# Relative attention on one core: raw scores in pairs of key tiles on two halves of TensorE's rows

## The chip, the core and the metric

The kernel runs on one core of one Trainium2 chip. A core has TensorE (matrix multiply into PSUM), VectorE, ScalarE, GpSimd and SyncE, each with its own stream of instructions, and 16 DMA engines. They meet only through semaphores. The metric is the device time of one execution in microseconds, and less is better.

## The reference

The whole computation is a mixture of experts, a softmax attention with relative positions, a second attention with a causal mask, and a second mixture of experts, on x of shape (2, 1024, 256). The change lies in the first attention:

```python
def _L0_attn_ref(x, Wq, bq, Wk, bk, Wv, bv, Wo, bo, rel_emb):
    ...
    q = split_heads(lin(x, Wq, bq))          # 16 heads of 16
    k = split_heads(lin(x, Wk, bk))
    v = split_heads(lin(x, Wv, bv))
    ...
    rel = rel_emb[idx]
    qk = jnp.einsum('bhld,bhrd->bhlr', q, k) / np.sqrt(HEAD_DIM)
    qk = qk + jnp.einsum('bhld,lrd->bhlr', q, rel)
    att = jax.nn.softmax(qk, axis=-1)
    out = jnp.einsum('bhlr,bhrd->bhld', att, v)
    ...
    return lin(out, Wo, bo)
```

The score of query l and key r is a product with the key and a product with a row of a table chosen by r - l.

## The kernel before

Values that need more than 16 bits are kept as a high and a low float16 part (HI, LO). A head has D = 16 values; the products high x high, high x low and low x high are laid under each other, so one head needs 48 rows of TensorE and two heads (or two shifted copies of the table) fill RK = 96 rows. `KT` (L1009) holds keys in this form for two heads at a time, `RS` (L903) the table in two forms: one with two shifted copies of three parts (for scores), one with four shifted copies of the high part alone (for raw scores), at the places FOUR.

`relative_attention` (L961) works on NB = 16 query tiles of 128 queries. A query tile has QT = 4 steps of LB = 32 queries; a step has RT = 8 key tiles of 128 keys. One PSUM bank of 512 values holds 16 heads x 32 queries for one key tile. There are 64 steps, n = 0 to 63.

A step n has these parts:

- Raw scores (`raw`, L1056), made one to two steps ahead: 8 matmuls for the keys (`keys`, L1040) and 8 for the table (`table`, L1046), 64 columns each, into one of two banks `rel_max_ps`. VectorE (`take`, L1218) folds the eight tiles into a running maximum `rel_top`. They only serve to find a value to subtract before the exponential.
- `turn` (L1070) transposes the maximum, VectorE reduces it (`peaks`, L1228), `row` (L1078) turns it into one row of negative peaks in partition 96, and ScalarE copies that (`copy_row`, L1150) into row 97 of the query operand `rel_step_q_rel`. So the table's matmul subtracts the peak.
- Scores (`score`, L1063): 8 key matmuls of 64 columns and 16 table matmuls of 32 columns a key tile, 96 and 97 rows, into one of two banks `rel_score_ps`.
- Exponentials: ScalarE writes the high part (L1168) and the full value (L1171), GpSimd the low part (L1186), through a ring of four. For key tile 3 VectorE casts the high part (`cast`, L1233).
- In the last step of a query tile TensorE also makes the outputs (`pv_tile`, L1090, L1102): 32 matmuls of 33 columns a key tile. `norm` (L1238) divides them; its reciprocal (L1244) marks the end of a query tile.

The order is written out by hand in `step` (L1108) for TensorE: before each score tile stands one raw tile of a later step. VectorE has its own order (L1253). Before that, it lays the queries of step n + 2 (`lay`, L1196) in three operations, out of `Q`: one for the key operand with every second head blanked by the mask `half`, one for the table of scores, one for the table of raw scores with the mask `quarter`. All three must be done (`laid`) before the raw scores of that step.

SyncE's queue (L1013) loads `Q`, a ring of QB = 4 query tiles, six transfers of 64 KB each, one for each part; from tile 4 on two more transfers a tile write blank rows into `expert_places`, which a later part of the kernel reads. ScalarE's queue loads the keys of the first batch, SyncE's those of the second. `RelativeRows` (L875) makes the table and the masks earlier, beside the projections.

## Time and profile before

| | us |
|---|---|
| median of 3 timed runs (2023.80, 2026.21, 2026.28) | 2026.21 |
| the profiled execution | 2009.35 |
| its span | 2007.6 |

The page's first part, busy time, share of the span and instructions of each engine (PE is TensorE's matmuls, PEld its weight loads, DVE VectorE, ACT ScalarE, POOL GpSimd):

```profile
PE 1628.3 (81%) x33896; PEld 1385.7 (69%) x33896; DVE 1434.8 (71%) x2925; ACT 1176.1 (59%) x2136; POOL 1150.5 (57%) x993
```

The profiled execution was shorter than the timed ones. Its rows give durations; the time to forecast is that of timed runs. Matmuls are pipelined and their shown ends are modelled, so the spacing of their starts is what to read.

### The profile page before, as it was taken

The page shows a single profiled execution, that of the slowest core. Times are in us where ns is not written, and L with a number is a line of the kernel's source. Part 1 is how long each engine was busy: PE and PEld are TensorE (multiplying, and loading weights), DVE is VectorE, ACT ScalarE, POOL GpSimd, SP SyncE. Part 2 cuts the span into 40 slices and gives each one's busy share as a digit, 9 for nine tenths or more (in the row PEclk, how much of TensorE's full clock was granted, in tenths as well). Part 3 has the DMA queues.
Part 4 walks back from the last instruction along what each step waited for, and adds up shares of the span by engine and source line. Part 5 has one row for each costly group of instructions (what it writes and reads, how often), then busy time and mean ns, then how long its engine had stood idle before and what let it go on. Part 6 is the DMA issues. An engine that isn't in the chain of part 4 may idle for free. (4 is left out here: it accounts for less than half of the span.)

```text
span 2007.6 us, 80344 instructions
## 1 busy us (share of the span) xinstructions
PE 1628.3 (81%) x33896; PEld 1385.7 (69%) x33896; DVE 1434.8 (71%) x2925; ACT 1176.1 (59%) x2136; POOL 1150.5 (57%) x993
## 2 busy tenths in 40 slices
PE   4999648999999999999997435959999998733994
PEld 3555438999999999899997323537767777633993
DVE  5777646777777777777885547958999996783663
ACT  3222314776677677677775335758888885642441
POOL 1222305887788787787886002437777775463554
PEclk7999777998999999999998667979999999965997
DMA  4000165111111111110001100441111112242454
GB/s 121 0 0 0 36 130 84 45 45 44 45 45 45 45 45 45 44 45 4 5 5 50 41 30 18 94 104 53 53 42 63 42 42 62 85 140 80 80 89 90
DMA packets 129278, 107.04 MB, mean 53 GB/s; under 512 B 66241, under 2 KB 116585, under 8 KB 128793
## 3 DMA queue, kind: packets, MB, share of 16 engines
q1 hardware_dynamic: 119892, 90.63, 16.3%
q0 software_dynamic: 8160, 10.38, 3.2%
q8 instruction: 241, 3.95, 0.8%
q10 hardware_dynamic: 932, 1.66, 0.7%
q14 instruction: 53, 0.43, 0.1%
HBM read 57.33 MB, written 46.75 MB: 52 GB/s over the span
## 5 line engine op out<-in xcount | busy, mean ns | idle before, releaser
L1186 POOL TENSOR_TENSOR rel_probs<-rel_prob_full,rel_probs 128x512 f16<-128x512 f32 x512 | 626.0, 1249 | 203.8 <-ACT rel_prob_full L1171 157.7
L1225 DVE TENSOR_TENSOR rel_top<-rel_max_ps,rel_top 128x512 f16<-128x512 f32 x458 | 312.3, 682 | 165.1 <-PE rel_max_ps L1051 164.8
L1168 ACT ACTIVATE rel_probs<-rel_score_ps 128x512 f16<-128x512 f32 x448 | 267.7, 598 | 213.3 <-PE rel_score_ps L1051 207.7
L1171 ACT ACTIVATE rel_prob_full<-rel_score_ps 128x512 f32<-128x512 f32 x512 | 304.2, 594 | 7.3 <-PE rel_score_ps L1051 6.2
L1969 POOL TENSOR_TENSOR heads_probs<-heads_prob_full,heads_probs 128x512 f16<-128x512 f32 (+3 forms) x256 | 248.4, 991 | 104.3 <-DVE heads_probs L2002 64.0
L1051 PE MATMUL rel_score_ps<-rel_step_q_rel,RS 97*128 97x32 f16 x8192 | 288.2, 177 | 3.1 <-issue 2.8
L1043 PE MATMUL rel_max_ps<-rel_step_q_key,KT 96*128 96x64 f16 x4192 | 215.3, 196 | 46.6 <-DVE rel_step_q_rel L1212 38.3
L1051 PEld LDWEIGHTS rel_score_ps<-rel_step_q_rel,RS 97*128 97x128 f16 x8192 | 249.2, 97 | 3.9 <-issue 3.6
L1996 DVE TENSOR_TENSOR heads_biased<-heads_ps,heads_toeplitz 128x512 f32<-128x512 f32 (+3 forms) x384 | 197.6, 541 | 42.6 <-PE heads_ps L1888 41.3
L1051 PE MATMUL rel_max_ps<-rel_step_q_rel,RS 96*128 96x64 f16 x4192 | 216.1, 196 | 7.6 <-issue 7.5
L1043 PE MATMUL rel_score_ps<-rel_step_q_key,KT 96*128 96x64 f16 x4096 | 208.8, 195 | 3.1 <-issue 3.1
L1043 PEld LDWEIGHTS rel_max_ps<-rel_step_q_key,KT 96*128 96x128 f16 x4192 | 161.4, 99 | 59.8 <-issue 26.9
L1051 PEld LDWEIGHTS rel_max_ps<-rel_step_q_rel,RS 96*128 96x128 f16 x4192 | 165.4, 100 | 7.1 <-issue 7.1
L1043 PEld LDWEIGHTS rel_score_ps<-rel_step_q_key,KT 96*128 96x128 f16 x4096 | 159.5, 100 | 4.2 <-issue 4.2
L1886 PE MATMUL heads_ps<-heads_q,causal_KT 128*128 128x512 f16 (+3 forms) x384 | 125.1, 330 | 39.7 <-DVE heads_biased L1996 25.3
L1954 ACT ACTIVATE heads_prob_full<-heads_biased,key_mask 128x512 f32<-128x512 f32 (+3 forms) x256 | 147.1, 586 | 12.8 <-DVE heads_biased L1996 12.8
L1911 PEld LDWEIGHTS heads_pv<-causal_V,heads_probs 128*128 128x128 f16 x2208 | 127.5, 103 | 31.4 <-POOL heads_probs L1969 0.2
L1911 PE MATMUL heads_pv<-causal_V,heads_probs 128*128 128x65 f16 x2208 | 140.0, 194 | 0.1
L1906 PE MATMUL heads_pv<-causal_V,heads_whole_probs 128*128 128x65 f32 x832 | 138.4, 284 | 0.0
L648 POOL TENSOR_TENSOR gate_parts<-gate_prod,gate_parts 128x512 f16<-128x512 f32 x40 | 46.3, 1156 | 154.9 <-ACT gate_parts L639 154.9
L2530 POOL DMA_INDIRECT row_sums<-causal_o x46 | 72.8, 1582 | 84.5 <-DMA row_sums<-causal_o 55.2
L1888 PE MATMUL heads_ps<-heads_q,causal_KT 128*128 128x512 f16 (+3 forms) x384 | 120.8, 328 | 0.0
(373 smaller groups left out, 3294.5 us busy)
## 6 DMA issues: line engine op xcount, KB each, us to landing
expert_places<-blank_row SPq DMA_DIRECT2D x22, 795.0 KB, 7.1
unit_queries<-causal_QT SPq DMA_DIRECT2D x16, 512.0 KB, 4.0
heads_toeplitz<-bias_tables SPq DMA_DIRECT2D x16, 512.0 KB, 4.1
heads_q<-unit_queries SPq DMA_DIRECT2D x32, 256.0 KB, 4.3
causal_KT<-in_L_ffn_W SPq DMA_DIRECT2D x16, 512.0 KB, 3.6
Q<-query_parts SPq DMA_DIRECT2D x96, 64.0 KB, 2.7
causal_o<-expert_places SPq DMA_DIRECT2D x23, 265.0 KB, 2.8
x_rows<-in_x SPq DMA_DIRECT2D x4, 512.0 KB, 5.7
```

What stands on the lines that cost most here:

```text
L1043: nc.tensor.matmul(bank[:, 2 * g * LB:2 * (g + 1) * LB], KT[0:RK, b, g, rt * P:(rt + 1) * P], qk[0:RK, u, 2 * g:2 * g + 2, :], start=(g == ...
L1051: last = nc.tensor.matmul(cols[:, :, j:j + together], RS[0:rows, form, x:x + P], moving[0:rows, u, j // together], start=False, stop=(j == ...
L1168: nc.scalar.activation(probs[:, HI, rt, :, q * LB:(q + 1) * LB], pz[:, rt % 2, :].rearrange("p (h l) -> p h l", l=LB), ACT.Exp)
L1171: nc.scalar.activation(full[:, rt % 4, :], pz[:, rt % 2, :], ACT.Exp).then_inc(full_ready, 1)
L1186: nc.gpsimd.tensor_tensor(probs[:, LO, rt, :, q * LB:(q + 1) * LB], full[:, rt % 4, :].rearrange("p (h l) -> p h l", l=LB), probs[:, HI, r ...
L1225: nc.vector.tensor_tensor(top[:, u % 2, :], pm[:, rt % 2, :], top[:, u % 2, :], ALU.max).then_inc(raw_free, 1)
L1886: nc.tensor.matmul(pz[:, i % 4, 0:w], KT[:, 0, at:at + P], q[:, v, first:first + w], start=True, stop=False)
L1906: last = nc.tensor.matmul(out, whole[:, n_par(v), at:at + P], V32[:, b * RT + j, :], start=(j == 0), stop=(j == t))
L1911: last = nc.tensor.matmul(out, probs[:, n_par(v), y, at:at + P], V[:, b * RT + j, x, :], start=(j == 0 and m == 0), stop=(j == t and m == 2))
L1954: nc.scalar.activation(full[:, m % 4, 0:w], sums[:, i % 4, 0:w], ACT.Exp, bias=side[:, key:key + 1]).then_inc(full_ready, 1)
L1969: nc.gpsimd.tensor_tensor(probs[:, n_par(v), LO, at:at + w], full[:, m % 4, 0:w], probs[:, n_par(v), HI, at:at + w], ALU.subtract).then_in ...
L1996: nc.vector.tensor_tensor(sums[:, i % 4, 0:w], pz[:, i % 4, 0:w], tile[:, v // 2, first - j * P:first - j * P + w], ALU.add).then_inc(sum_ ...
```

## The change

The raw scores of key tiles c and c + 4 are made together. The keys' and the table's operands for them lie on partitions 0 to 63 for the first and 64 to 127 for the second, four groups of 16 rows each, high parts only: four heads at a time against the keys (`KT2`, moving operand 128 columns), four shifted copies of the table (`RS2`). The matmuls alternate between the halves and write two banks; there are three banks of raw scores for two, and the transposed maximum and the peak row now share one bank. A pair stands ahead of every second score tile. The scores keep their form, but read their key operand straight from a loaded ring `QK` in which the other heads' places are blank, so the laying for keys goes; `QK2` is the same for raw scores. Raw queries have their own laying (`lay_raw`) and semaphore. VectorE blanks the rings at the start. A query tile has 28 transfers for 6; the rings are QL = 2 and QB = 3 tiles long; the blank places are written from tile 3 on. Raw scores of steps that don't exist are no longer made.

```diff
@@ RelativeRows
+        self.groups = s.sb("rel_groups", [P, 8], F32)
...
-                sp.dma_start(RS[r:r + D, 0, x:RW], parts[:, hl, 0:2 * S - 1 - l]).then_inc(self.placed, 16)
-        for l, group in enumerate(FOUR):
-            r = group * D
-            x = AHEAD * LB + 1 + l
-            sp.dma_start(RS[r:r + D, 1, x:RW], parts[:, HI, 0:2 * S - 1 - l]).then_inc(self.placed, 16)
+                sp.dma_start(RS[r:r + D, x:RW], parts[:, hl, 0:2 * S - 1 - l]).then_inc(self.placed, 16)
+        for i in range(2):
+            for l in range(4):
+
+                r, x = 64 * i + D * l, AHEAD * LB + 4
+                sp.dma_start(self.RS2[r:r + D, x:RW2], parts[:, HI, 3 + i * S // 2 - l:RW2 + i * S // 2 - AHEAD * LB - 1 - l])\
+                    .then_inc(self.placed, 16)
...
-QB = 4
+QL, QB = 2, 3
...
-        pm = s.banks("max_ps", 2)
+        pm = s.banks("max_ps", 3)
+        pt = s.banks("turn_ps", 1)
...
-        pt = s.banks("turn_ps", 1)
-        ptop = s.banks("top_ps", 1, F16)
+
+        ptop = pt[:, 0, :].bitcast(F16)
+        prow = pt[RK:RK + 1, 0, :]
...
+        LOADS = 16 * 28
...
+                for i in range(2):
+                    for hh in range(4):
+                        r = 64 * i + D * hh
+                        engine.dma_start(KT2[r:r + D, b], kd[HI, :, b * S + i * S // 2:b * S + (i + 1) * S // 2].rearrange(
+                            "(g f d) t -> f d g t", f=4, d=D)[hh]).then_inc(key_loaded[b], 16)
...
                     if m >= QB:
-                        sp.wait_ge(laid, QT * (m - QB + 1))
-                    at, tok = m % QB * P, m * P
+                        sp.wait_ge(keyed, QT * (m - QB + 1))
+                    else:
+                        sp.wait_ge(blank, 2 * (m + 1))
+                    if m >= QL:
+                        sp.wait_ge(laid, QT * (m - QL + 1))
+                        sp.wait_ge(raw_laid, QT * (m - QL + 1))
+                    lay_at, at, tok = m % QL * P, m % QB * P, m * P
+                    of = lambda hl: qd[hl, :, tok:tok + P].rearrange("(h d) t -> d h t", d=D)
+                    for r in range(8):
+                        sp.dma_start(Q2[r * D:(r + 1) * D, :, lay_at:lay_at + P], of(HI)).then_inc(q_loaded, 16)
+                        sp.dma_start(QK2[r * D:(r + 1) * D, r % 4::4, at:at + P], of(HI)[:, r % 4::4, :]).then_inc(q_loaded, 16)
                     for r in range(6):
-                        sp.dma_start(Q[r * D:(r + 1) * D, :, at:at + P], qd[QPARTS[r % 3], :, tok:tok + P].rearrange(
-                            "(h d) t -> d h t", d=D)).then_inc(q_loaded, 16)
+                        sp.dma_start(Q[r * D:(r + 1) * D, :, lay_at:lay_at + P], of(QPARTS[r % 3])).then_inc(q_loaded, 16)
+                        sp.dma_start(QK[r * D:(r + 1) * D, r // 3::2, at:at + P], of(QPARTS[r % 3])[:, r // 3::2, :])\
+                            .then_inc(q_loaded, 16)
...
+                def raw(n, c):
+
+                    u, b = n % 2, n // STEPS
+                    at = LB * (n % (QT * QB))
+                    first = RT * n + 2 * c
+                    if c == 0:
+                        pe.wait_ge(raw_laid, n + 1)
+                    if first >= 2:
+
+                        pe.wait_ge(raw_free, first - 1)
+                    banks = [pm[:, (first + i) % 3, :] for i in range(2)]
+                    for g in range(NH // 4):
+                        for i in range(2):
+                            rows = slice(64 * i, 64 * i + 64)
+                            nc.tensor.matmul(banks[i][:, 4 * g * LB:4 * (g + 1) * LB], KT2[rows, b, g, c * P:(c + 1) * P],
+                                             QK2[rows, 4 * g:4 * g + 4, at:at + LB], start=(g == 0), stop=False)
+                    for j in range(0, LB, 4):
+                        x = place(n, c, j)
+                        for i in range(2):
+                            rows = slice(64 * i, 64 * i + 64)
+                            last = nc.tensor.matmul(banks[i].rearrange("p (h l) -> p h l", l=LB)[:, :, j:j + 4],
+                                                    RS2[rows, x:x + P], q4[rows, u, j // 4],
+                                                    start=False, stop=(j == LB - 4))
+                            if j == LB - 4:
+                                last.then_inc(raw_ready, 1)
...
+                                                QK[0:RK, 2 * g:2 * g + 2, at:at + LB], start=(g == 0), stop=False)
+                    if rt == RT - 1:
+                        last.then_inc(keyed, 1)
...
+                    if n + 1 < N:
+                        raw(n + 1, 2)
+                    score(n, 0)
+                    score(n, 1)
+                    if n + 1 < N:
+                        raw(n + 1, 3)
+                    score(n, 2)
+                    score(n, 3)
+                    if n + 2 < N:
+                        raw(n + 2, 0)
+                    out(0)
+                    score(n, 4)
+                    if n + 1 < N:
+                        turn(n + 1)
+                    out(1)
+                    score(n, 5)
+                    out(2)
+                    if n + 2 < N:
+                        raw(n + 2, 1)
+                    if n + 1 < N:
+                        row(n + 1)
+                    score(n, 6)
+                    out(3)
+                    score(n, 7)
+                    out(4, 5, 6, 7)
...
-                            if rt == 6:
-                                copy_row(n + 1, (q + 1) % QT)
+                            if rt == 5 and n + 1 < N:
+                                copy_row(n + 1)
...
+                for m in range(QB):
+                    nc.vector.memset(QK2[:, :, m * P:(m + 1) * P], 0.0).then_inc(blank, 1)
+                    nc.vector.memset(QK[:, :, m * P:(m + 1) * P], 0.0).then_inc(blank, 1)
...
+                    if n + 1 < N:
+                        take(n + 1, 4, 5)
+                    if n + 2 < N:
+                        lay_raw(n + 2)
+                    if n + 1 < N:
+                        take(n + 1, 6, 7)
+                    if before is not None:
+                        norm(before, 3 * before)
+                    if n + 2 < N:
+                        take(n + 2, 0, 1)
+                    if n + 1 < N:
+                        peaks(n + 1)
+                    for rt in CAST:
+                        cast(n, u, rt)
+                    if n + 2 < N:
+                        take(n + 2, 2, 3)
+                        lay(n + 2)
```

## Rows read from the trace of the kernel before

**Rows 1.** Windows: us, busy PE, PEld, DVE, ACT, POOL (count), clock, DMA share, GB/s.
```profile
418.80:909.15 490.35, 462.78 (x15680) 450.38 (x15676) 364.92 (x561) 348.33 (x640) 391.51 (x321) 0.97 0.16 46
909.15:1049.30 140.15, 135.21 (x4710) 131.87 (x4707) 111.45 (x169) 104.34 (x193) 117.53 (x97) 1.00 0.02 5
```

**Rows 2.** Timeline, VectorE's reciprocals: start us, duration us, engine, line, operation, count, [idle before].
```profile
909.15 0.25 DVE L1244 RECIPROCAL rel_inv<-rel_pv_ps 128x16 f32<-128x16 f32 x1
...
1049.32 0.25 DVE L1244 RECIPROCAL rel_inv<-rel_pv_ps 128x16 f32<-128x16 f32 x1
```

**Rows 3.** Timeline, TensorE, one raw tile and one score tile at full clock.
```profile
972.69 0.39 PE L1043 MATMUL rel_max_ps<-rel_step_q_key,KT 96*128 96x64 f16 x8
...
972.92 0.40 PE L1051 MATMUL rel_max_ps<-rel_step_q_rel,RS 96*128 96x64 f16 x8
...
973.15 0.40 PE L1043 MATMUL rel_score_ps<-rel_step_q_key,KT 96*128 96x64 f16 x8
...
973.39 0.56 PE L1051 MATMUL rel_score_ps<-rel_step_q_rel,RS 97*128 97x32 f16 x16
...
973.79 0.39 PE L1043 MATMUL rel_max_ps<-rel_step_q_key,KT 96*128 96x64 f16 x8
```

**Rows 4.** Timeline, GpSimd, after the outputs and in the step behind.
```profile
416.48 3.93 POOL L1186 TENSOR_TENSOR rel_probs<-rel_prob_full,rel_probs 128x512 f16<-128x512 f32 x3 [3.17 <-ACT rel_prob_full L1171]
...
421.71 9.86 POOL L1186 TENSOR_TENSOR rel_probs<-rel_prob_full,rel_probs 128x512 f16<-128x512 f32 x8 [1.30 <-DVE rel_probs L1235]
```

**Rows 5.** Timeline, TensorE, around the peak row.
```profile
480.97 0.56 PE L1051 MATMUL rel_score_ps<-rel_step_q_rel,RS 97*128 97x32 f16 x16
...
481.46 0.38 PE L1081 MATMUL rel_turn_ps<-minus_ident,rel_peak 128*1 128x128 f16 x4
...
481.77 0.41 PE L1043 MATMUL rel_max_ps<-rel_step_q_key,KT 96*128 96x64 f16 x8
```

**Rows 6.** Groups by line, 300 to 1250 us: count, busy us, mean ns, idle before.
```profile
L1043 PEld LDWEIGHTS rel_max_ps<-rel_step_q_key,KT 96*128 96x128 f16 x4176 | 160.4, 99 | 38.0 <-DVE rel_step_q_rel L1212 20.0 <-DVE rel_top L1222 7.0 <-issue 5.1
```

**Rows 7.** Timeline, TensorE, at the start of a step's fifth raw tile.
```profile
930.02 0.41 PE L1043 MATMUL rel_max_ps<-rel_step_q_key,KT 96*128 96x64 f16 x8 [0.60 <-DVE rel_step_q_rel L1212]
```

**Rows 8.** Groups by line, the same stretch, VectorE.
```profile
L1206 DVE TENSOR_TENSOR rel_step_q_key<-Q,half 96x512 f16<-96x512 f16 x64 | 62.8, 982 | 0.0
...
L1235 DVE CAST rel_probs<-rel_prob_full 128x512 f16<-128x512 f32 x64 | 49.4, 772 | 0.0
...
L1230 DVE TENSOR_REDUCE rel_peak<-rel_top_ps 128x4 f16<-128x512 f16 x65 | 44.3, 681 | 6.7 <-PE rel_top_ps L1074 6.7
```

**Rows 9.** Timeline, TensorE, a stall in its own stream.
```profile
540.79 0.53 PE L1043 MATMUL rel_score_ps<-rel_step_q_key,KT 96*128 96x64 f16 x7 [2.77 <-issue]
```

**Rows 10.** Windows, the stretch around it.
```profile
536.00:548.00 12.00, 9.23 (x241) 8.99 (x238) 6.86 (x11) 6.08 (x13) 8.71 (x7) 0.72 0.26 74
```

**Rows 11.** Timeline, TensorE, one raw tile at half clock.
```profile
490.43 0.59 PE L1043 MATMUL rel_max_ps<-rel_step_q_key,KT 96*128 96x64 f16 x8
...
491.25 0.61 PE L1043 MATMUL rel_score_ps<-rel_step_q_key,KT 96*128 96x64 f16 x8
```

**Rows 12.** Timeline, SyncE's queue and VectorE at the stage's start.
```profile
278.51 20.81 SPq L1023 DMA_DIRECT2D Q<-query_parts  x12
...
296.64 0.69 DVE L1206 TENSOR_TENSOR rel_step_q_key<-Q,half 96x512 f16<-96x512 f16 x1 [18.41 <-DMA Q<-query_parts]
```

**Rows 13.** Windows, the stage's start and a later load of queries.
```profile
278.00:297.00 19.00, 0.00 (x0) 0.00 (x0) 0.58 (x2) 0.00 (x0) 0.00 (x0) 0.58 0.92 104
...
382.00:388.00 6.00, 5.39 (x181) 5.14 (x178) 5.40 (x9) 4.42 (x9) 5.64 (x6) 1.00 0.31 69
```

**Rows 14.** DMA queues, 278 to 297 us: packets, MB, share of 16 engines.
```profile
q10 hardware_dynamic: 864, 1.57, 66.8%
q1 hardware_dynamic: 1632, 0.39, 25.2%
```

**Rows 15.** Timeline, SyncE's queue, a later load of queries.
```profile
382.77 4.19 SPq L1023 DMA_DIRECT2D Q<-query_parts  x6
```

236 lines of the change are left out of this document (94 added, 142 removed).

## The prediction

> **What bounds the kernel now.** I read the page's engine totals first, then cut the span into stretches, then went into the stretch that the diff touches. Relative attention runs from the first score at about 311 us to the last output at 1092 us, 39% of the span. In its last three undisturbed query tiles TensorE is busy 135.2 of 140.2 us, VectorE 111.5, GpSimd 117.5, ScalarE 104.3 [rows 1]: TensorE sets the pace, but GpSimd is not far behind. One query tile (four steps) ends every 46.7 us: the reciprocals at 909.15 and 1049.32 us are three tiles apart [rows 2]. Ten tiles from 418.80 to 909.15 us took 49.0 us each; there the granted clock was 0.97, not 1.00 [rows 1]. The other 61% of the span is not touched.
>
> Inside a step I looked for the spacing of starts, since the modelled ends overlap. At the full clock a raw tile is 8 key matmuls and 8 table matmuls of 64 columns: 972.69 to 972.92 and on to 973.15 us, 0.23 each, 0.46 us in all, 28.8 ns a matmul. A score tile is 0.24 for its 8 key matmuls and 0.40 for 16 table matmuls of 32 columns, 25 ns each: half the columns save only 3.8 ns [rows 3]. So there is a least spacing of about 25 ns, and that decides much below. GpSimd needs 9.86 us for the 8 tiles of a step, 1.23 each; in a query tile it stands idle 3.17 us after the outputs and 1.30 us for a cast of VectorE [rows 4].
>
> **The change, part by part.**
>
> *The raw scores.* Before, two raw tiles are 32 matmuls in 0.92 us. After, a pair is 8 key matmuls of 128 columns and 16 table matmuls of 64 columns, on rows 0-63 and 64-127 in turn. No row of before shows two halves of the rows at work together, so I bound it. If the halves overlap wholly, a pair streams 4 x 128 + 8 x 64 = 1024 columns; at 64 columns in 28.8 ns less its small fixed part, about 27 ns [rows 3], that is 0.43 us. If they don't overlap, it is 8 x 55 ns for the keys and 16 x 28.8 for the table, 0.90 us. If they overlap but no two matmuls start closer than the 25 to 26 ns of the score tiles, the keys stay at 0.23 us and the table takes 16 x 26 = 0.42: 0.65 us. I take 0.65, since the 25 ns are measured on just such pairs of load and matmul.
>
> By the Trainium skill, "TensorE: Matmul & The Clock Gate", Part 3 on row and column tiling, matmuls on different row groups start about 4 ns apart. That would make the 0.43 us, and the sum would fall as in the first rival. The same page, in "Wait — 56ns, not 53.3ns?", says starts never come closer than about 25 ns however few the columns; the 25 ns of the score tiles agree. No run here shows yet which of the two holds for row halves.
>
> *Going into and out of the halves.* The peak row (`row`, L1078) writes one partition out of 96, a narrow slice of the array, between two full-width groups, so it is the nearest thing to a change of form. The 16 table matmuls before it start at 480.97 and should be done issuing after 0.40 us, at 481.37; the row starts at 481.46. Its four 128-column matmuls should take 4 x 55 = 0.22 us; the next group starts 0.31 later [rows 5]. So 0.09 goes in and 0.09 out, 0.18 together. Between 0 and 0.58 (twice a whole weight load, 99 ns [rows 6], and the last matmul's length, 0.39 less 7 x 0.029 = 0.19 us [rows 3]) I take 0.17 a pair. A pair then costs 0.82 against 0.92, 0.10 less; with 16 pairs a query tile, 1.6 us less.
>
> The Trainium skill, "TensorEngine Tiling (Array Packing)", Key Properties, speaks against the change: "Mode switching requires drain". The 0.09 us either side of the row agree in kind with it.
>
> *Waits.* At the start of two steps in each query tile TensorE waits 0.60 us for the third laying-out of queries [rows 7], because the raw scores of n+2 read it. The change lays raw queries apart and earlier: 1.2 us a query tile goes. The laying for keys (0.98 us, 64 times, [rows 8]) leaves VectorE. What is late next is the order on VectorE: peaks (0.68), cast (0.77) [rows 8] and the take of tile 2 stand between `row` and the first raw pair of the next step, while TensorE has only two score tiles (1.28) to do. I put 0.7 us a query tile for new waits of this kind, between 0 and 2. Net: 46.7 - 1.6 - 1.2 + 0.7 = 44.6 us, 2.1 less; times 16, -34 us.
>
> *GpSimd as a floor.* With one VectorE laying less beside it I expect its tile at 1.21 instead of 1.23 (an estimate). 32 x 1.21 = 38.7, plus the idle 3.2 after the outputs and 1.3 for the cast [rows 4], is 43.2 us: just under 44.6, so it caps anything better.
>
> *Half clock.* After a stall of 2.77 us for "issue" [rows 9] TensorE runs on with the clock at 0.72 in the 12 us around it [rows 10]; such places follow the writing of blank places. There a raw tile takes 0.82 us (490.43 to 491.25) [rows 11], a pair 1.64; the new pair, streaming at 1.2 GHz, about 0.86 + 0.17. Some 50 us of the stage run so, about three steps: 3 x 4 x 0.5 more than counted = -6 us. The writes stay (13 batches for 12), so the stalls stay.
>
> *Start.* Before, VectorE waits 18.4 us for the first queries [rows 12] while 6 query and 6 key transfers keep the DMA engines 92% busy [rows 13]. Queries cost 0.252 x 19 x 16 / 1632 = 47 ns of one engine a packet, keys 0.668 x 19 x 16 / 864 = 235 ns a 2 KB packet [rows 14]. After, the first tile is 28 transfers with 4864 packets for 1536, and the keys get 8 more transfers (512 packets of 1 KB, at half the key price 120 ns). That is 4864 x 47 + 512 x 120 + 768 x 235 ns = 470 engine-us for 253; over 16 engines at 0.92, 32 us for 17. Uncontended queries ran at 0.31 x 6 x 16 / 1536 = 19 ns a packet [rows 13], which gives 23 us. So +6 to +15, and I take +10. The two blank fills ahead of it, 2048 values a partition each, are at most 4 x 0.68 = 2.7 us each by the reduction of 512 values [rows 8]; the keys move meanwhile, so they cost nothing more. The waits `blank` and `keyed` stand at the head of SyncE's queue, and behind them stand the loads, the second keys and the blank places. Later loads have more than four steps (over 40 us) for 28 issues; six took 4.19 us in steady state [rows 15], so 20 us: hidden.
>
> *End and edges.* Steps 62 and 63 no longer compute raw tiles of steps that don't exist: 12 x 0.46 plus turn and row, 6 us, of which some 2 lie beside GpSimd or were counted already: -4. `RelativeRows` gets four more transfers and loses eight selects on GpSimd, beside projections: 0.
>
> **Sum.** -34 - 6 + 10 - 4 = -34 us. On the profiled execution (2009.35 us, span 2007.6) it gives 1975. The three timed runs have their median at 2026.21, 17 us above it, and the time asked for is like theirs: 2026.2 - 34 = 1992 us. Its own range is 1975 to 2015.
>
> **The rivals.**
> - *Full overlap, no 25 ns spacing* (17%). A pair is 0.43 + 0.17 = 0.60: 5.1 us less a query tile on TensorE. GpSimd's floor stops it at 43.2: -3.5 x 16 = -56, -8 at half clock, +10, -4: 1968 us. For it: different rows and different banks. Against: 25 ns at half the columns.
> - *The halves don't overlap* (16%): the change doesn't do what it says. Its place is the raw pair, the price 0.90 + 0.17 against 0.92, +2.4 us of TensorE in each query tile; less 0.5 of waits, +30 in all, +6 from start and end: 2062 us. It decides as soon as a pair takes over about 0.95 us.
> - *A full drain at each change of form* (8%), 0.29 us twice: a pair is 1.23, +5 us a query tile less 1 of waits, +64 us, +6 from start and end: 2096 us. Against it: the 0.09 us at the row.
> - *Query loads fall behind* (7%): at the start an issue took 20.81 / 12 = 1.7 us [rows 12]. If that held, 28 would take 48 us, more than a query tile; 1.3 x 12 = +16 over the tiles with writes, -8 over the other four, +6: 2040 us.
> - *The gain is given back* (7%): VectorE's order and GpSimd hold the step near 10 us, and the first load eats the rest: 2026 us.
>
> **How the numbers follow.** The forecast has 45%. Faster: 45 + 17 = 62%. Slower: 16 + 8 + 7 = 31%. Within 0.2% (4 us, about what a measurement can tell from no change): 7%. The range reaches from the first rival to the second, and leaves out the full drain (8%) and the far sides of those two (some 12%): 1962 to 2062 us.
>
> **What would show it.** A raw pair's starts in the timeline: 24 matmuls in 0.65 us with 0.09 either side (0.43: first rival; 0.90: second). Reciprocals 44.6 us apart at full clock. No wait for the laying at a step's start, a new short one for a take. VectorE's first wait for the queries near 28 us. I would be wrong if the pair's own time or the change of form is off by 0.1 us, since that is 26 us over 256 pairs.

## The result, and the profile after

| | us |
|---|---|
| changed kernel, median of 4 timed runs | 2014.3 (2012.18 to 2017.84) |
| kernel before, beside it | 2025.99 (2023.8 to 2026.28) |
| ratio, 95% interval | 0.9948 [0.9922, 0.9973] |
| profiled execution after, its span | 2017.84, 2016.0 |

The change makes the kernel 11.7 us faster, between 5 and 16 by the interval. The forecast was 34 us, to 1992: the direction was right, the size three times too large.

The page of the kernel after, engine totals (columns as in the table of before):

```profile
span 2016.0 us, 76123 instructions
...
PE 1569.0 (78%) x31648; PEld 1291.5 (64%) x31648; DVE 1420.0 (70%) x2850; ACT 1161.7 (58%) x2135; POOL 1112.3 (55%) x984
```

TensorE has 59 us less to do than before (1628.3), and yet this profiled execution is 8.5 us longer than the profiled one of before, which had been 17 us under its own timed runs. So totals don't tell the story here. Timeline of the kernel after, TensorE, a raw pair between two score tiles at full clock; it answers [rows 3]:

```profile
974.27 0.41 PE L1093 MATMUL rel_score_ps<-QK,KT 96*128 96x64 f16 x8
974.52 0.56 PE L1100 MATMUL rel_score_ps<-rel_step_q_rel,RS 97*128 97x32 f16 x16
975.01 0.40 PE L1072 MATMUL rel_max_ps<-QK,KT 64*128 64x128 f16 x8
975.24 0.40 PE L1078 MATMUL rel_max_ps<-rel_raw_q_rel,RS 64*128 64x64 f16 x16
975.57 0.41 PE L1093 MATMUL rel_score_ps<-QK,KT 96*128 96x64 f16 x8
```

The 16 table matmuls of the score start at 974.52 and are issued after 0.40 us, at 974.92. The pair starts at 975.01 (0.09 to go in), its keys take 0.23 us, its table 0.33 with the 0.09 of going out. The trace's single starts bear the split out: the two matmuls of the two halves start 3 ns apart, the next two 29 ns later, and from the last of them (975.447) to the next group (975.570) it is 0.12 us, 0.09 more than one spacing. All of it is 0.65 us where the two raw tiles of before took 0.92. So TensorE is relieved of 16 x 0.27 = 4.3 us a query tile.

The tile is not 4.3 us shorter. Timeline of the kernel after, VectorE's reciprocals of the first query tile, of the fifteenth and of the last; they answer [rows 2]:

```profile
381.01 0.25 DVE L1274 RECIPROCAL rel_inv<-rel_pv_ps 128x16 f32<-128x16 f32 x1
...
1057.76 0.25 DVE L1274 RECIPROCAL rel_inv<-rel_pv_ps 128x16 f32<-128x16 f32 x1
...
1097.78 0.26 DVE L1274 RECIPROCAL rel_inv<-rel_pv_ps 128x16 f32<-128x16 f32 x1 [9.24 <-PE rel_pv_ps L1131]
```

Fourteen tiles take 676.8 us, 48.3 each. Before, the same fourteen (372.07 to 1049.32) took 48.4. The best tiles, those with no stall in them, take 45.5 us for 46.7: 1.2 less, not 4.3.

Two things eat it. The first shows in the steps without outputs. Timelines of the kernel after, GpSimd and then VectorE in the step from 978 to 988 us; the last field is the idle time before and its releaser; they answer [rows 4]:

```profile
978.32 9.41 POOL L1219 TENSOR_TENSOR rel_probs<-rel_prob_full,rel_probs 128x512 f16<-128x512 f32 x8 [0.36 <-DVE rel_probs L1265]
988.09 9.40 POOL L1219 TENSOR_TENSOR rel_probs<-rel_prob_full,rel_probs 128x512 f16<-128x512 f32 x8 [0.36 <-DVE rel_probs L1265]
```

```profile
978.16 1.47 DVE L1255 TENSOR_TENSOR rel_top<-rel_max_ps,rel_top 128x512 f16<-128x512 f32 x2
979.55 1.51 DVE L1243 TENSOR_TENSOR rel_step_q_rel<-Q,half 96x512 f16<-96x512 f16 x1
...
982.29 1.07 DVE L1235 TENSOR_TENSOR rel_raw_q_rel<-Q,quarter 128x512 f16<-128x512 f16 x1
...
986.76 1.25 DVE L1265 CAST rel_probs<-rel_prob_full 128x512 f16<-128x512 f32 x1
987.94 1.47 DVE L1255 TENSOR_TENSOR rel_top<-rel_max_ps,rel_top 128x512 f16<-128x512 f32 x2
```

The step is 978.32 to 988.09, 9.77 us, and that is GpSimd's eight low parts (9.41) and its wait for the cast (0.36). VectorE has next to no idle time in the step either. TensorE, with its 4.3 us free, waits for the two of them.

The second is a stall of TensorE, not seen so often before. Timeline of the kernel after, SyncE's queue and TensorE, and windows of 2 us of the same stretch (columns as in [rows 1]); they answer [rows 9, 10]:

```profile
513.92 2.02 SPq L1046 DMA_DIRECT2D expert_places<-blank_row  x2
```

```profile
523.82 1.63 PE L1131 MATMUL rel_pv_ps<-V,rel_probs 128*128 128x33 f16 x51 [3.34 <-issue]
```

```profile
516.00:518.00 2.00, 2.00 (x73) 1.88 (x70) 1.82 (x3) 1.47 (x3) 1.77 (x2) 1.00 1.04 345
518.00:520.00 2.00, 2.00 (x85) 2.00 (x82) 0.23 (x1) 1.29 (x3) 1.42 (x2) 1.00 1.10 296
520.00:522.00 2.00, 0.48 (x20) 0.38 (x15) 0.00 (x0) 0.00 (x0) 0.89 (x1) 0.99 0.75 164
522.00:524.00 2.00, 0.18 (x6) 0.18 (x7) 0.00 (x0) 0.00 (x0) 0.00 (x0) 0.50 0.03 4
524.00:526.00 2.00, 2.00 (x67) 1.96 (x66) 0.00 (x0) 0.00 (x0) 0.00 (x0) 0.50 0.03 8
526.00:528.00 2.00, 2.00 (x61) 1.91 (x56) 1.44 (x3) 0.57 (x2) 0.00 (x0) 0.50 0.00 0
```

The tile's blank places are two transfers of 795 KB each. They land some 7 us after their issue and fill all DMA engines for some 5 us at up to 345 GB/s. At their end TensorE stands 3.34 us with nothing that the profile shows as awaited ("issue"), and then runs on at half clock to about 528 us. Behind the first reciprocal eleven query tiles after have such a stall of 1 us or more; the profiled execution of before has four. Of the stretch from 300 to 1100 us, 110 us are at half clock, for 70 before.

What TensorE waits for there can be read from the DMA queues. Queue 8 ("instruction") carries packets of 16 KB, one every 4.0 us (median); their number fell from 241 to 223 when TensorE's instructions fell from 67,792 to 63,296, so they are taken for TensorE's instruction stream. DMA queues of the kernel after from 515 to 521 us, in the burst, where there is no such packet, and from 521 to 523, behind it (packets, MB, share of 16 engines):

```profile
q1 hardware_dynamic: 1494, 1.54, 91.3%
```

```profile
q1 hardware_dynamic: 98, 0.09, 21.5%
q8 instruction: 1, 0.02, 3.2%
```

One instruction packet landed at 514.99 us and the next, 7.4 us behind it, at 522.34; TensorE resumes at 523.82. All eleven stalls end 1.3 to 1.6 us after such a packet has landed, and so do the four of before (1.4 to 1.6). The late packet takes 1.0 us, no longer than the others, so it started late. This is how a TensorE looks that runs out of instructions while data fills the DMA engines.

Loads do it too. The longest stall of the stage, 8.13 us up to 346.39, stands where no blank places are written: the keys of the second batch are being loaded, windows 334 to 342 us have a DMA share of 1.08 to 1.09 at only 123 GB/s, and no instruction packet starts between 330.79 and 343.56. Before, the same place costs 5.58 us (up to 318.70).

### The profile page after: what moved, and what is told of

Read it like the earlier page. It is cut to its first block and busy times, and to the rows that moved or that the text cites. A ratio compares the mean times of both kernels' runs of the same rounds, so it can differ in the third digit from the quotient of the medians.

```text
span 2016.0 us, 76123 instructions
## 1 busy us (share of the span) xinstructions
PE 1569.0 (78%) x31648; PEld 1291.5 (64%) x31648; DVE 1420.0 (70%) x2850; ACT 1161.7 (58%) x2135; POOL 1112.3 (55%) x984
## 5 line engine op out<-in xcount | busy, mean ns | idle before, releaser
L1219 POOL TENSOR_TENSOR rel_probs<-rel_prob_full,rel_probs 128x512 f16<-128x512 f32 x512 | 597.1, 1196 | 239.3 <-ACT rel_prob_full L1204 172.0
L1255 DVE TENSOR_TENSOR rel_top<-rel_max_ps,rel_top 128x512 f16<-128x512 f32 x448 | 307.8, 687 | 168.7 <-PE rel_max_ps L1078 141.0
L1093 PE MATMUL rel_score_ps<-QK,KT 96*128 96x64 f16 x4096 | 214.9, 198 | 16.4 <-ACT rel_prob_full L1204 4.0
L1093 PEld LDWEIGHTS rel_score_ps<-QK,KT 96*128 96x128 f16 x4096 | 159.0, 100 | 42.7 <-issue 14.4
L1072 PE MATMUL rel_max_ps<-QK,KT 64*128 64x128 f16 x2048 | 109.0, 229 | 63.4 <-DVE rel_raw_q_rel L1235 33.6
L1945 PEld LDWEIGHTS heads_pv<-causal_V,heads_probs 128*128 128x128 f16 x2208 | 127.6, 103 | 31.2 <-POOL heads_probs L2003 0.2
L1131 PE MATMUL rel_pv_ps<-V,rel_probs 128*128 128x33 f16 x4096 | 121.9, 179 | 27.9 <-issue 22.1
L1131 PEld LDWEIGHTS rel_pv_ps<-V,rel_probs 128*128 128x128 f16 x4096 | 112.5, 97 | 31.8 <-issue 23.7
L1940 PEld LDWEIGHTS heads_pv<-causal_V,heads_whole_probs 128*128 128x128 f32 x832 | 115.9, 192 | 0.0
```

What stands on the lines that cost most here:

```text
L1093: last = nc.tensor.matmul(bank[:, 2 * g * LB:2 * (g + 1) * LB], KT[0:RK, b, g, rt * P:(rt + 1) * P], QK[0:RK, 2 * g:2 * g + 2, at:at + LB] ...
L1131: last = nc.tensor.matmul(pv[:, h // 8, (h % 8) * 33:(h % 8 + 1) * 33], probs[:, hl, rt, h, :], V[:, b * RT + rt, h, :], start=(rt == 0 an ...
L1219: nc.gpsimd.tensor_tensor(probs[:, LO, rt, :, q * LB:(q + 1) * LB], full[:, rt % 4, :].rearrange("p (h l) -> p h l", l=LB), probs[:, HI, r ...
L1255: nc.vector.tensor_tensor(top[:, n % 2, :], pm[:, at % 3, :], top[:, n % 2, :], ALU.max).then_inc(raw_free, 1)
L1940: last = nc.tensor.matmul(out, whole[:, n_par(v), at:at + P], V32[:, b * RT + j, :], start=(j == 0), stop=(j == t))
L1945: last = nc.tensor.matmul(out, probs[:, n_par(v), y, at:at + P], V[:, b * RT + j, x, :], start=(j == 0 and m == 0), stop=(j == t and m == 2))
```

## The experiments

The profiled execution of before was 17 us under its timed ones, timed runs of it on one chip lie up to 21 us apart (2002.49 to 2023.29), and its median ran from 2009 to 2026 us from one chip to the next. A difference between medians of different chips is therefore soft, and so is one of ratios to before. The runs below lean on pairs of kernels and on the spacing of reciprocals in the traces (from the first to the fifteenth of the sixteen, fourteen tiles, where nothing else is said).

**The writes last.** The loop that writes blank places is moved behind all loads, in the kernel after and in the kernel before:

```diff
-                    if m >= QB:
-                        first, last = ((m - QB + i) * (NSLOT // ROWS) // (NB - QB) for i in range(2))
...
+                for m in range(QB, NB):
+                    first, last = ((m - QB + i) * (NSLOT // ROWS) // (NB - QB) for i in range(2))
...
                 sp.wait_ge(q_loaded, LOADS * NB)
```

> The kernel after with the 26 writes of blank places issued behind the last load of queries instead of two behind each tile's load. Theory A (a burst of these writes starves TensorE's own instruction stream; the stall brings half clock): without them the query tiles up to about the thirteenth come every 45.5 us at full clock with no stall of over 1 us, where the kernel after has 48.3 on average; the last two tiles get worse. Net 10 to 25 us faster than the kernel after, 1990 to 2004 us. Theory B (the 28 query loads of a tile cause the stalls): tiles stay near 48.3 and stalls of 2 to 3 us remain in most tiles; total within 5 us of 2014.

> The kernel before with the same move of the writes: the control. Theory A: tiles at 46.7 us in all but the last, 1995 to 2015 us. Theory B: the six loads of a tile cause the stalls, total within 5 us of 2026. If A holds for both, the difference between this and the run above is what the pairs of halves are worth without stalls: 1.2 us a tile, some 19 us, less 9 for the start.

After: 2013.98 us (0.9961 [0.9946, 0.9975] of before at 2021.67). Before: 2025.77 (1.0022 [1.0004, 1.0040]). Neither gains in sum, where theory A expected 10 us or more of each, but the trace shows where the stalls went. Eleven tiles of the kernel after, 426.39 to 929.77 us, take 45.8 us each with no "issue" stall over 0.65 us; the two beside which all writes now stand (the thirteenth and fourteenth spacing) take 52 and 70.5. In the kernel before, ten tiles with no writes take 47.1, the two beside the writes 72.8 and 59. So with no writes beside it a tile gains 1.3 us by the change. Windows of the kernel after with its writes last, columns as above:

```profile
426.40:929.80 503.40, 461.43 (x15848) 425.47 (x15845) 402.17 (x574) 373.20 (x705) 410.75 (x353) 0.99 0.14 32
975.00:1040.00 65.00, 44.56 (x1149) 41.26 (x1147) 29.94 (x49) 30.33 (x57) 31.66 (x28) 0.66 1.09 256
```

Without the writes the granted clock is 0.99; under them it is 0.66, and TensorE is idle a third of the time. The stalls follow the writes wherever they are put: nine of 1.9 to 2.9 us in the kernel after, each again ended by an instruction packet (1.3 to 1.5 us behind its landing).

**The writes by step.** The same blank places, in four pieces a query tile instead of one, each held back until the laying of one more step is done:

```diff
-                        first, last = ((m - QB + i) * (NSLOT // ROWS) // (NB - QB) for i in range(2))
+                        for s in range(QT):
+                            if s:
+                                sp.wait_ge(laid, QT * (m - QL + 1) + s)
+                            first, last = ((QT * (m - QB) + s + i) * (NSLOT // ROWS) // (QT * (NB - QB)) for i in range(2))
...
```

> The kernel after with each tile's writes cut into four pieces, held apart by the laying of queries of each step. Theory A: a piece of about 370 KB is over in some 1.2 us, before TensorE's stream runs dry, so stalls over 1 us vanish nearly everywhere: tiles near 45.5 to 46 us, total 1975 to 1990 us. If it is the amount written and not the length of a burst that counts, the stalls are cut in smaller ones and the total stays within 5 us of 2014.

> The kernel before with its writes in four pieces a tile. Theory A: tiles at 46.7 us, total 1995 to 2005 us. If the amount counts: 2026 within 5. Against the run above it tells what the change is worth when neither stalls: 8 to 15 us for it.

After: 1992.42 us (0.9851 [0.9829, 0.9873]), 21.9 us less than the changed kernel on another chip, and some 20 by the ratios to before. Before: 1996.85 (0.9874 [0.9853, 0.9895]), 24.8 less than the kernel before in the same batch. Both gain about what theory A expected (1975 to 1990 and 1995 to 2005 us), the kernel after a little less, and the rival, no change, is out. Windows from the first to the fifteenth reciprocal, the kernel after with writes by step, then the kernel before with them:

```profile
378.70:1031.60 652.90, 588.78 (x20154) 541.91 (x20151) 510.46 (x729) 475.39 (x897) 522.42 (x449) 0.99 0.23 59
```

```profile
366.80:1035.00 668.20, 637.38 (x21959) 618.24 (x21956) 518.19 (x785) 486.88 (x896) 548.54 (x449) 1.00 0.13 38
```

The clock is 0.99 and 1.00, and no stall of either is over 1.2 us in this stretch. Now the change can be read without the stalls: 46.6 us a tile for 47.7, so 1.1 less over fourteen tiles (-15); the first reciprocal 11.9 us later (366.78 to 378.67); the last tile 2.4 shorter. That is -5.9 us in the trace and -4.4 in the medians. TensorE's busy time fell by 48.6 us in the stretch, the stretch by 15.3: two thirds of what the halves save are lost here.

**The halves in turn.** To the kernel of the last pair (after): all of the first half's matmuls, then all of the second's, instead of alternating.

```diff
-                    for g in range(NH // 4):
-                        for i in range(2):
+                    for i in range(2):
+                        for g in range(NH // 4):
...
-                    for j in range(0, LB, 4):
-                        for i in range(2):
+                    for i in range(2):
+                        for j in range(0, LB, 4):
```

> The kernel after with its writes by step (1992.4 us), and in each pair all key matmuls of the first half, then all of the second, then the table's the same way, so two neighbours never lie on different rows. Theory (the halves overlap and TensorE had 0.65 us for a pair, going in and out included): the pair grows to about 1.0 us, 0.35 x 16 = 5.6 us of TensorE a query tile; GpSimd's pace hides most, the tile ends at 47 to 48 for 46.6 us, total 2000 to 2020 us. Rival (the order of the two halves doesn't matter): pair and total unchanged within 5 us.

2017.49 us (2002.25 to 2029.89; 1.0010 [0.9976, 1.0044] of before at 2014.88), 25 us more than with alternating halves, which ran on another chip. Timeline of it, TensorE, one pair:

```profile
822.10 0.41 PE L1075 MATMUL rel_max_ps<-QK,KT 64*128 64x128 f16 x8
822.33 0.53 PE L1081 MATMUL rel_max_ps<-rel_raw_q_rel,RS 64*128 64x64 f16 x16
822.79 0.41 PE L1096 MATMUL rel_score_ps<-QK,KT 96*128 96x64 f16 x8
```

A pair takes 0.69 us from its start to the next group where the alternating one takes 0.56. Its keys still take 0.23 us, so four matmuls on one half and then four on the other overlap as well as in alternation. Only the table, eight and eight, grows, from 0.33 to 0.46. Both are far less than the 0.90 of no overlap. That the halves work at the same time is shown; the order of issue costs the pair 0.13 us, a third of what was expected.

The 0.13 us are 2.1 us of TensorE a query tile, and the tiles became 1.7 us longer (48.3 for 46.6). But the one is not the other. Windows of the same trace, five tiles (641.28 to 873.05) and the three tiles ahead of them:

```profile
641.30:872.90 231.60, 216.70 (x7211) 202.12 (x7207) 182.29 (x261) 169.22 (x321) 187.25 (x161) 1.00 0.25 64
485.70:641.30 155.60, 150.46 (x4328) 142.07 (x4325) 99.09 (x158) 101.74 (x194) 111.69 (x97) 0.77 0.21 56
```

At full clock five tiles take 46.4 us each, no more than with alternating halves: TensorE's 2.1 us are hidden, since TensorE does not bound. The three tiles at a clock of 0.77 take 51.8 each. Between the first and the fifteenth reciprocal the trace has 126 us of half clock for 14 with alternating halves, in five stretches of 24 us and a short one, and no stall over 1 us beside them. So the tiles' loss is the clock. Why it fell more often here stays open. The expected 2000 to 2020 us was met by another mechanism than the one expected.

**More loads.** The kernel before with writes by step, and 22 more loads a query tile into a spare buffer, as many and as large as those that the change adds.

```diff
...
+                    for r in range(8):
+                        sp.dma_start(more[r * D:(r + 1) * D, :, 0, :], of(HI)).then_inc(more_loaded, 16)
+                        sp.dma_start(more[r * D:(r + 1) * D, r % 4::4, 1, :], of(HI)[:, r % 4::4, :]).then_inc(more_loaded, 16)
+                    for r in range(6):
+                        sp.dma_start(more[r * D:(r + 1) * D, r // 3::2, 2, :], of(QPARTS[r % 3])[:, r // 3::2, :]).then_inc(more_loaded, 16)
```

> The kernel before with its writes by step (1996.9 us), and 22 more transfers of queries a tile, those that the change adds, into a place that nobody reads. Theory A (only bursts of large writes starve TensorE; loads of 256-byte packets cause stalls under 1 us): total 1997 to 2007 us. Rival (the loads are the price that the change pays all along): 2012 us or more, with half clock in most tiles.

2007.67 us (0.9974 [0.9953, 0.9996]), 10.8 over the same kernel without them on another chip, and 20 by the ratios to before. That is between what theory A and the rival expected. In the traces the first reciprocal comes 7.1 us later (373.86), a tile takes 48.1 us for 47.7, and the last reciprocal comes 11.9 us later. The rival's sign, half clock in most tiles, is absent: there is none between the first and the fifteenth reciprocal. So the loads cost 7 us at the start and 0.3 us a tile after it. At the start VectorE's wait for its first queries hardly grows here (18.7 us for 17.8, the extra loads stand behind its own), but TensorE has two "issue" stalls, of 4.18 and 3.63 us, for one of 4.98.

**A quarter off GpSimd.** Low parts for 12 of the 16 heads; the low parts of the other four are left at zero, so a part of the computation is left out. In the kernel after with writes by step (twice, on two chips), and in the kernel before with them.

```diff
-                pool.sem_inc(lo_ready, 4)
+                pool.memset(probs[:, LO, :, 12:16, :], 0.0).then_inc(lo_ready, 4)
...
-                            nc.gpsimd.tensor_tensor(probs[:, LO, rt, :, q * LB:(q + 1) * LB],
...
+                            nc.gpsimd.tensor_tensor(probs[:, LO, rt, 0:12, q * LB:(q + 1) * LB],
...
```

> The kernel after with its writes by step, and GpSimd makes the low parts of the probabilities for 12 of 16 heads only (the other four heads' low parts are zero, so their outputs are a little coarser). GpSimd's time a key tile falls from 1.18 to about 0.9 us. Theory (steps without outputs are held at 9.8 us by GpSimd and its wait for VectorE's cast): such a step falls to 8.6 to 9.2 us, total 1955 to 1975 us. Rival (VectorE's order of takes, peaks, cast and laying holds the step): 9.5 us or more a step, total within 10 us of 1992.

> Edit: the kernel before with the writes spread by step (e4), and GpSimd makes the low parts of the weights for 12 of the 16 heads only (the low parts of the last four are left at zero, so a part of the computation is left out). Theory (GpSimd caps what the change gains: before the change TensorE binds at some 46.7 us a tile and GpSimd is close behind; after it GpSimd binds): the kernel before gains much less from this than the changed one did (30 us): about 5 to 12 us, to 1985 to 1992 us, and set against the changed kernel with the same cut (1962 us) the change is then worth 23 to 30 us, which is near what the forecast gave it. Rival (the changed kernel gained from lighter VectorE-GpSimd traffic that the kernel before would gain from as well, and the change is small whatever GpSimd does): the kernel before gains 20 us or more too, to 1977 us or less.

> Edit: the changed kernel with the writes spread by step and low parts for 12 of the 16 heads (the same edit as in e7), once more beside the same cut in the kernel before, on the same chip. Theory: 1955 to 1968 us as in the earlier batch, 23 to 30 us under the kernel before with the same cut. Rival: within 10 us of it.

After: 1962.03 us (0.9769 [0.9730, 0.9809]), and 1960.87 on the second chip (0.9742 [0.9710, 0.9774]). Before: 1979.85 there (0.9843 [0.9812, 0.9874]). Side by side the change is now worth 19.0 us. That is short of the 23 to 30 expected and well over the rival's 10. The kernel before lies under the 1985 to 1992 us that were expected of it. How much the cut gave it the medians leave open: 17.0 us against the same kernel without the cut on another chip, which is near the rival's 20, but 6 us by the ratios (0.9874 to 0.9843). For the kernel after it is 30 and 32 us, and 16 and 22 by the ratios (0.9851 to 0.9769 and 0.9742). The traces of the stage decide: the last reciprocal moves by 30.2 and 31.2 us in the kernel after and by 10.4 in the kernel before. The kernel after falls from 46.6 to 44.5 and 44.6 us a tile, the kernel before from 47.7 to 47.1. So the same cut is worth 2.0 us a tile after the change and 0.6 before it, and with it the change is worth 2.5 us a tile for 1.1 without. What GpSimd does, with what it does to VectorE (below), bounds the changed kernel and hardly the one before. With the cut GpSimd no longer holds the step: in the trace of the second chip it works 7.45 us of 9.09 (481.00 to 490.09) and waits 1.64 for the cast, and VectorE for its part stands 1.05 us for raw scores of TensorE.

VectorE changes too, though none of its work was touched. Timeline of the kernel after with three quarters, second chip, VectorE in a step without outputs:

```profile
489.93 1.48 DVE L1258 TENSOR_TENSOR rel_top<-rel_max_ps,rel_top 128x512 f16<-128x512 f32 x2
491.32 1.01 DVE L1246 TENSOR_TENSOR rel_step_q_rel<-Q,half 96x512 f16<-96x512 f16 x1
...
493.56 0.59 DVE L1238 TENSOR_TENSOR rel_raw_q_rel<-Q,quarter 128x512 f16<-128x512 f16 x1
```

The laying for scores takes 1.01 us for 1.51, the raw laying 0.59 for 1.07, the cast (480.50 us in the same trace) 0.42 for 1.25. The takes, which read PSUM, stay at 1.48 for two. The kernel after shows the same without any edit, where GpSimd happens to be idle (1004.41 to 1010.57 and 1013.97 to 1016.65 us). Timeline of it, VectorE and GpSimd:

```profile
1009.84 0.42 DVE L1235 TENSOR_TENSOR rel_raw_q_rel<-Q,quarter 128x512 f16<-128x512 f16 x1
1010.57 3.40 POOL L1219 TENSOR_TENSOR rel_probs<-rel_prob_full,rel_probs 128x512 f16<-128x512 f32 x3 [6.16 <-ACT rel_prob_full L1204]
1016.16 0.42 DVE L1265 CAST rel_probs<-rel_prob_full 128x512 f16<-128x512 f32 x1
```

The raw laying and the cast take 0.42 us there, and a laying for scores that meets no low part 0.58. So these three stretch beside GpSimd's instructions, and the two engines' work in a step is coupled, with no semaphore between these instructions: to say that the engines meet only through semaphores was too much.

The Trainium skill says it on the page "SBUF — State Buffer", section "Who interferes with whom": a VectorE instruction with both inputs in SBUF contends with GpSimd's reads, and so does a copy or cast in a 2-port mode, while one with at most one SBUF input doesn't. The rows agree case by case: layings and cast stretch, takes don't; in which mode the cast runs no row shows. That page has the loser blocked for a whole instruction; the steps from 0.42 to 1.07 and from 0.58 to 1.51 us would fit that, but no run here separates it from a slower pace.

**The cast earlier.** On VectorE the cast of tile 3 is put ahead of the peaks.

```diff
+                    for rt in CAST:
+                        cast(n, u, rt)
                     if n + 1 < N:
                         peaks(n + 1)
-                    for rt in CAST:
-                        cast(n, u, rt)
```

> The kernel after with its writes by step, and VectorE casts key tile 3 before it reduces the peaks. If GpSimd's wait for the cast (0.36 us a step in full-clock steps, 2.7 behind the outputs) is what is left over its own 9.4 us: three steps of each tile fall by 0.36, and 1.2 more behind the outputs, total 1970 to 1985 us. If the peak row then comes late instead: TensorE waits for the peaks some 0.7 us a step, total 1992 to 2010 us.

1990.97 us (0.9903 [0.9866, 0.9941]) for 1992.42 on another chip, 46.9 us a tile for 46.6: no gain. Both expected effects are there and cancel. From the first to the fifteenth tile GpSimd's waits for the cast fall from 56 to 49 us, and TensorE's waits for the peaks grow from 11 to 37 us. The order between these two is not what holds the step.

**Raw loads apart.** The loads that the first raw scores need get semaphores of their own, for queries and keys; this kernel too has its writes by step.

```diff
-        LOADS = 16 * 28
+        LOADS = 16 * 12
+        RAW_LOADS = 16 * 16
...
-                        dve.wait_ge(q_loaded, LOADS * (n // QT + 1))
+                        dve.wait_ge(raw_loaded, RAW_LOADS * (n // QT + 1))
...
-                pe.wait_ge(key_loaded[0], 16 * 14)
+                pe.wait_ge(raw_key_loaded[0], 16 * 8)
```

> Edit: to the changed kernel with the writes spread by step (e3), the loads that the first raw scores need (Q2, QK2 and KT2) get semaphores of their own, so that the first laying, at the start of the loop, waits for 16 of the 28 query loads and 8 of the 14 key loads; the rest is waited for by the first laying for scores. Theory (the start's 9 us are loads queued on SP ahead of the first laying, where VectorE stands 24.1 us for them): the first reciprocal moves from 378.7 to about 371 and the kernel takes about 1985 us, 7 less than with the spread writes alone. Rival (the first raw scores only move, and the scores then stand for the rest of the loads, or TensorE's start is set by the exponential's chain): the first reciprocal stays within 2 us of 378.7 and the time is 1990 to 1993 us.

1982.75 us (0.9864 [0.9835, 0.9892] of before at 2009.36). VectorE's first wait is 18.4 us for 24.2, the first reciprocal comes at 373.96 us for 378.67, 4.7 earlier (7 were expected), and the last at 1063.42 for 1071.95. The start's share is shown in the trace. The median is 9.7 us under that of the earlier kernel, but the ratio to before is no better, since before ran faster on this chip; how much of the 9.7 is the edit is open; in the stage's trace it is 8.5, of which the edit explains the 4.7 at the start.

**No cast on VectorE.** To the kernel with raw loads apart: ScalarE writes the fp16 weights of tile 3 as of all others. The whole computation is done.

```diff
-        CAST = (3,)
+        CAST = ()
```

> Edit: to the kernel of e9 (changed kernel, writes spread by step, raw loads apart), ScalarE writes the fp16 weights of tile 3 itself as it does for the other seven, so VectorE makes no cast and GpSimd never waits for one. The whole computation is done. Theory (in steps without outputs GpSimd's eight low parts of some 1.2 us follow each other without a gap except for the 0.37 us in which it waits for the cast, and that sum is the step's 9.78 us; VectorE is busy throughout as well, partly because the two slow each other): the gap goes and VectorE gets 0.4 to 1.3 us free, the step falls to 9.4 to 9.5 us, the tile from 46.4 to about 45.4 us, and the kernel from 1983 to about 1968 us. Rival (ScalarE, with 17 instructions of 0.50 us from start to start in 9.78 us, becomes the bound with one more: 9.1 us of its own, plus its waits for scores and for GpSimd's buffers of 0.4 us each in that step): the step stays at 9.8 us or grows to 10, and the kernel takes 1980 to 1995 us.

1965.34 us (1963.48 to 1969.66), 0.9723 [0.9698, 0.9747] of before at 2022.52. The reciprocals go from 376.43 to 1012.90 us, 45.5 us a tile for 46.4; 45.4 was expected. Timeline of it, GpSimd:

```profile
530.89 17.42 POOL L1230 TENSOR_TENSOR rel_probs<-rel_prob_full,rel_probs 128x512 f16<-128x512 f32 x15 [0.43 <-ACT rel_prob_full L1215]
```

Here are fifteen low parts in a row without a gap, 1.16 us each. The wait for the cast (54 us from the first to the fifteenth reciprocal) is gone, and with it one of VectorE's three instructions that stretch beside GpSimd. Most of it comes back as waits for ScalarE's exponentials, 116 us for 72, but the sum is less and the tile shorter. The rival, ScalarE as the bound at 1980 us or more, is out. This is the fastest kernel with the whole computation, faster than both kernels of the case.

## Why the prediction was right and wrong

*TensorE bounds, GpSimd is close* [rows 1]. Right of the kernel before: the cut of GpSimd's work gave it only 0.6 us a tile.

*The pair at 0.65 us and 0.17 for the form.* Over-costed. With both changes of form the pair takes 0.65, not 0.82. The 0.09 us at the row [rows 5] carried over, on either side. The error was the 25 ns between starts: it is a spacing of matmuls on the same rows, and here 16 table matmuls take 0.33 - 0.09 = 0.24 us, 15 ns each. The mechanism is that of the first rival (full overlap). Taken by itself it would have made the gain larger than forecast, so it is not what failed. The Trainium skill, "TensorE: Matmul & The Clock Gate", Part 3, has row groups start about 4 ns apart; the 3 ns between the starts of the two halves agree with it, and a least spacing of 25 ns does not hold across halves.

*Waits: -1.2 and +0.7.* The wait for the laying [rows 7] went, as said. The new waits are for takes: in the kernel with writes by step TensorE waits for them 22.2 us in the steady stretch, 1.6 a tile for the 0.7 put in. They are the symptom of the next point.

*GpSimd's floor of 43.2 us.* This is the step that failed, and it hid that the pair was cheaper than thought. Not 43.2 but 46.7 us is what the round takes: with writes by step the tile from 570.07 to 616.76 us is GpSimd's whole round (45.5 in the best tiles of the kernel after). It is 37.3 us of work, less than the 38.7 forecast, and 9.4 of idle, where I had 4.5. Timeline of that kernel, GpSimd:

```profile
570.07 9.41 POOL L1222 TENSOR_TENSOR rel_probs<-rel_prob_full,rel_probs 128x512 f16<-128x512 f32 x8 [2.69 <-DVE rel_probs L1268]
579.85 9.40 POOL L1222 TENSOR_TENSOR rel_probs<-rel_prob_full,rel_probs 128x512 f16<-128x512 f32 x8 [0.37 <-DVE rel_probs L1268]
...
610.68 3.39 POOL L1222 TENSOR_TENSOR rel_probs<-rel_prob_full,rel_probs 128x512 f16<-128x512 f32 x3 [4.76 <-ACT rel_prob_full L1207]
616.76 8.30 POOL L1222 TENSOR_TENSOR rel_probs<-rel_prob_full,rel_probs 128x512 f16<-128x512 f32 x7 [2.69 <-DVE rel_probs L1268]
```

The idle after the outputs is 4.76 us, not 3.17; the wait for the cast behind them 2.69, not 1.30; and there are three more waits of 0.4 for the cast and two for exponentials (0.8 together), which I took for nothing. I copied GpSimd's idle times from a kernel in which TensorE was late, and did not ask what they become when it isn't. I also priced VectorE's layings as if they kept their length; the laying for scores went from 869 to 1271 ns a piece. It takes 1.5 us where GpSimd is beside it all the time and 0.6 to 0.75 elsewhere. Of the rivals this is the fifth, "the gain is given back", which I gave 7% and put at 2026 us; it gave back most, not all.

*Half clock: -6, "the stalls stay".* Wrong in the profiled execution: eleven stalls for four, 110 us of half clock for 70. But the medians don't bear out that the change made the stalls dearer: spreading the writes gave the kernel after some 20 to 22 us and the kernel before 24.8. So the profiled execution of before, 17 us under its timed runs, probably had fewer stalls than they had, and what falls out of the sum is the -6. I had read the stall in one place [rows 9, 10] and named what it follows, but did not price it; it costs either kernel more than the change is worth.

*Start: +10.* The number is right, +8.9 in the profiled pair and +11.9 with the writes by step, but in part by luck. The wait for the queries was to come near 28 us and is 24.1 for 18.4. It begins 6.6 us later, behind the six blank fills (0.91 us each) that I took for free; SyncE's first load leaves 2.1 us later for them. And TensorE's stall beside the key loads, 8.13 us for 5.58, was not in the sum. The 7.1 us of the run with more loads are not this path, since VectorE's wait hardly grew there. *End: -4.* The last tile takes 40.0 us for 42.7: -2.7, near enough.

*Sum.* With stalls out of both kernels: -15 for the tiles, +12 at the start, -2 at the end, -5.9 us. The measured -11.7 has an interval of about -5 to -16 us, so some of the difference to -5.9 may be chance, and whether the burst of writes costs the changed kernel a few us less is open.

What is open: why the clock falls where no stall is near, as with the halves in turn. That TensorE's stalls are waits for its own instructions rests on the times of the instruction packets; no run moved those packets alone. Nor is it separated how much of the step's bound is GpSimd's own length and how much VectorE's; both edits that helped relieve both.

## What to carry to other kernels

When the bounding engine is relieved, work out the next engine's whole round anew, its waits in each kind of step included, and not from its idle times in the old trace: here 4.3 us of TensorE a tile became 1.1. Cut large background writes into pieces of a step each; that alone was worth 20 to 25 us in either kernel, more than the change itself. When a variant comes out slower, compare its tiles at equal granted clock before you blame the edit. And where VectorE and GpSimd are both nearly full, move those VectorE instructions first that read only SBUF: one cast given to ScalarE was worth 0.9 us a tile.

## What the runs showed of the hardware

- Matmuls on rows 0-63 and 64-127, issued in alternation to different banks, overlap nearly wholly: the two of the two halves start 3 ns apart, and 16 of 64 columns take 0.24 us, 15 ns each, for 28.8 on full rows [rows 3]. Issued half after half, eight matmuls of 128 columns take the same 0.23 us, and the 16 of 64 columns 0.13 us more.
- Going from 96-row matmuls to halves costs 0.09 us, and back 0.09.
- A burst of 1.6 MB on all DMA engines at about 300 GB/s is followed by a stall of TensorE of up to 3.34 us with no semaphore to wait for, and by 3 to 10 us at a granted clock of 0.50. In quarters of that size the stalls behind the first reciprocal were 1.4 us at most. Key loads at 123 GB/s with a DMA share of 1.08 stalled it 8.13 us.
- Such a stall ends 1.3 to 1.6 us after a 16 KB packet of the queue "instruction" has landed (all eleven of the kernel after); these packets come every 4.0 us, and 4.6 to 7.4 us apart ahead of a stall.
- Beside a busy GpSimd a VectorE product of two SBUF operands took up to 1.51 us for 0.59, a cast of 512 values 1.25 for 0.42; instructions that read PSUM kept their 0.69. Where GpSimd was idle the same raw laying and cast took 0.42 in the same trace.
